# A segment-wise memory attention: read-outs in four 32-row pieces, score products in two 64-row pieces, and the memory update as two accumulated products

**Profiler page.** How to read it: one execution, slowest core, us unless ns; L and a number is a source line. 1 busy time by engine, 2 the same in 40 slices (tenths; PEclk the granted TensorE clock), 3 DMA queues, 4 the chain that set the end, 5 groups by cost and what they waited for, 6 DMA issues and landing times. The chain is left out here.

```text
span 1139.5 us, 24541 instructions; the slowest of 8 cores (1133.5 to 1139.5 us)
## 1 busy us (share of the span) xinstructions
PE 1004.7 (88%) x9466; PEld 665.0 (58%) x9466; DVE 781.1 (69%) x1569; ACT 648.2 (57%) x1422; POOL 367.2 (32%) x635
## 2 busy tenths in 40 slices
PE   4999977899989859888779999999998688889997
PEld 2454425676666424444457868686876365457885
DVE  4436325589999636899638888899988645475653
ACT  3334237776666548989856656666554144227763
POOL 2433422022344126798611031212121245242000
PEclk9999997999999979999989999999999968989999
DMA  8402600000000050000020000100000061003651
GB/s 272 141 1 83 212 1 1 1 2 1 2 1 2 1 194 1 1 1 1 1 81 2 2 2 3 39 2 2 2 2 2 3 208 38 1 2 119 196 156 48
DMA packets 13452, 52.20 MB, mean 46 GB/s; under 512 B 2635, under 2 KB 2891, under 8 KB 10008
## 3 DMA queue, kind: packets, MB, share of 16 engines
q1 hardware_dynamic: 12904, 47.49, 12.8%
q10 hardware_dynamic: 432, 3.15, 0.9%
HBM read 49.58 MB, written 1.05 MB: 44 GB/s over the span
## 5 line engine op out<-in xcount | busy, mean ns | idle before, releaser
L643 ACT ACTIVATE x_probs<-x_banks,x_ntop 128x77 f32<-128x77 f32 x256 | 79.2, 335 | 22.5 <-DVE x_ntop L525 22.5
L1297 POOL TENSOR_TENSOR a_rs<-a_mv,all_eps 128x1 f32<-128x1 f32 x16 | 3.0, 190 | 204.0 <-DVE a_mv L1346 204.0
L1102 PE MATMUL f_banks<-store_first,f_qxT 128*128 128x512 bf16 x128 | 41.6, 409 | 21.9 <-ACT f_qxT L1038 21.9
L1112 PE MATMUL f_banks<-store_store,f_qhT 128*128 128x512 bf16 x256 | 57.9, 379 | 2.3 <-DVE all_x L1023 1.5
L2084 DVE TENSOR_TENSOR store_store<-store_store 128x1024 bf16<-128x1024 f32 x30 | 37.2, 1241 | 28.0 <-ACT store_store L2134 27.9
L643 ACT ACTIVATION_READ_ACCUMULATOR x_probs<-x_banks,x_ntop 128x1 f32 x256 | 55.1, 215 | 0.0
L987 DVE SCALAR_TENSOR_TENSOR f_hid<-f_banks,store_scale,f_b 128x512 f32<-128x512 f32 x64 | 45.3, 745 | 13.4 <-DMA f_b<-in_b_f 8.9
L1638 PE MATMUL a_banks<-a_xh,store_wh 128*128 128x128 bf16 x512 | 50.4, 222 | 3.2 <-ACT a_v L1531 1.8
L2389 PE MATMUL l_banks<-all_x,store_store 128*128 128x256 bf16 x384 | 48.4, 277 | 4.2 <-DVE all_x L2112 3.2
L1638 PE MATMUL a_banks<-a_xl,store_wh 128*128 128x128 bf16 x512 | 50.5, 222 | 0.0
L1638 PE MATMUL a_banks<-a_xh,store_wl 128*128 128x128 bf16 x512 | 50.2, 221 | 0.0
(11 more groups left out here) (380 smaller groups left out, 3027.5 us busy)
## 6 DMA issues: line engine op xcount, KB each, us to landing
store_store<-in_w_f SPq DMA_DIRECT2D x32, 512.0 KB, 4.6
store_store<-in_w_f SPq DMA_DIRECT2D x8, 1024.0 KB, 15.0
all_x<-in_x SPq DMA_DIRECT2D x16, 256.0 KB, 3.2
store_store<-in_w_x SPq DMA_DIRECT2D x4, 1024.0 KB, 9.4
store_store<-in_w_a ACTq DMA_DIRECT2D x3, 1024.0 KB, 11.0
store_store<-in_w_x0q SPq DMA_DIRECT2D x1, 1024.0 KB, 8.1
store_store<-in_w_x0k SPq DMA_DIRECT2D x1, 1024.0 KB, 10.8
store_store<-in_w_x0v SPq DMA_DIRECT2D x1, 1024.0 KB, 13.0
```

What stands on the lines that cost most here:

```text
L643: e = nc.scalar.activation(probs[:, p, h], psS(j)[:, n], ACT.Exp, bias=ntop[:, p, h:h + 1], accum_out=total[:, p, h:h + 1])
L1102: mm = nc.tensor.matmul(psH(n), qxT[:, p, c, :], ffn.up(c)[:, n * D:(n + 1) * D], start=c == 0, stop=c == DC - 1)
L1112: mm = nc.tensor.matmul(psY, qhT[:, p, c, :], ffn.down(c), start=c == 0, stop=c == FC - 1)
```

**Old kernel.**

| what | value |
|---|---|
| median of 3 runs | 1141.67 us (1141.2 to 1142.63) |
| the profiled execution: its own time | 1141.28 us |
| its span on the slowest core | 1139.5 us |
| TensorE matmuls busy | 1004.7 us (88%), 9466 instructions |
| TensorE weight loads busy | 665.0 us (58%) |
| VectorE busy | 781.1 us (69%) |
| ScalarE busy | 648.2 us (57%) |
| GpSimd busy | 367.2 us (32%) |
| granted TensorE clock, mean of core 0 | 0.950 |

**Task.**

```python
def _infini_attention(x, W_q, W_k, W_v, W_o, beta_param):      # second layer, B=2, T=2048, D=512
    # H = 16 heads of dk = 32, S = 32 segments of SEG = 64 tokens, Qs, Ks, Vs: (S, B, H, 64, 32)
    def step(carry, qkv):
        M, z = carry                                    # (B, H, 32, 32) and (B, H, 32)
        q, k, v = qkv
        sq = _sigma(q)                                  # elu(q) + 1
        denom_q = jnp.sum(sq * z[:, :, None, :], axis=-1, keepdims=True) + EPS
        A_mem = jnp.matmul(sq, M) / denom_q
        scores = jnp.matmul(q, jnp.swapaxes(k, -2, -1)) * inv_sqrt_dk
        scores = jnp.where(causal, -jnp.inf, scores)
        A_dot = jnp.matmul(jax.nn.softmax(scores, axis=-1), v)
        A_s = beta * A_mem + (1.0 - beta) * A_dot
        sk = _sigma(k)
        denom_k = jnp.sum(sk * z[:, :, None, :], axis=-1, keepdims=True) + EPS
        V_prev = jnp.matmul(sk, M) / denom_k
        M_new = M + jnp.einsum('bhtk,bhtv->bhkv', sk, v - V_prev)
        z_new = z + jnp.sum(sk, axis=-2)
        return ((M_new, z_new), A_s)
    (M, z), outs = jax.lax.scan(step, (M0, z0), (Qs, Ks, Vs))
```

**Modification.**

`memory` is kept as four heads below each other in 128 rows and 33 columns a chunk. A read-out is sixteen matmuls of 32 rows, one a head, in place of four of 128 rows. A score product is two matmuls of 64 rows and 128 columns in place of one of 128 rows and 256 columns. The denominators are negated, so that v_prev comes out negative, and the update multiplies sigma(k) first by v and then by minus v_prev into the same PSUM sums; the difference on VectorE is gone, and so is the tile `v`. The addition to `memory` is one instruction in place of four. The stages are put in another order on three engines, and the PSUM banks are dealt out anew.

```diff
-        self.memory = ph.sb("memory", [P, DC, HC * (DK + 1)])
+        self.memory = ph.sb("memory", [P, DC, DK + 1])
...
-        self.kdiag = self.kdiag_flat.rearrange("p (b c s g t) -> p b c s g t", b=2, c=DC, s=2, g=HC)
+        self.kdiag = self.kdiag_flat.rearrange("p (b c s g t) -> p b c s g t", b=2, c=DC, s=2, g=2)
...
-        v = ph.sb("v", [P, 2, D])
+        minus_beta = ph.sb("minus_beta", [P, H])
...
-        psT, psA, psB, psP = ps[:, 0], ps[:, 1], ps[:, 2], ps[:, 5]
-        psS = ps[:, 3:5].rearrange("p b n -> p (b n)")
-        psM = (ps[:, 6:8].rearrange("p b (c n) -> p (b c) n", c=2)[:, :, 0:HC * (DK + 1)]
-               .rearrange("p c (g n) -> p c g n", g=HC))
+        psT, psA, psP, psB = ps[:, 0], ps[:, 1], ps[:, 6], ps[:, 7]
+        psS = ps[:, 2:4].rearrange("p b n -> p (b n)")
+        psR = [ps[:, first:first + HC, 0:DC * (DK + 1)].rearrange("p g (c n) -> p g c n", c=DC) for first in (4, 2)]
+        psU = ps[:, 4, 0:DC * (DK + 1)].rearrange("p (c n) -> p c n", c=DC)
...
 # VectorE, read_memory(s)
-                    nc.vector.tensor_scalar(flat_den, psM[:, :, :, DK], 1e-6, None, ALU.add).then_inc(den_ready, 1)
+                    nc.vector.tensor_scalar(flat_den, psR[s][:, :, :, DK], 1e-6, -1.0, ALU.add, ALU.mult).then_inc(den_ready, 1)
...
-                    nc.vector.tensor_tensor(vd[here, p, :, 0:DK], heads(v[here, p]), heads(v_prev[here]),
-                                            ALU.subtract).then_inc(vd_ready, 1)
...
 # VectorE, remember(s)
-                    for g in range(HC):
-                        r = slice(g * DK, (g + 1) * DK)
-                        block = memory[r].rearrange("p c (g n) -> p c g n", g=HC)[:, :, g]
-                        nc.vector.tensor_tensor(block, psM[r, :, g], block, ALU.add).then_inc(m_ready, 1)
+                    nc.vector.tensor_tensor(memory[:], psU, memory[:], ALU.add).then_inc(m_ready, 1)
...
-            run_stages(dve, [(4, shift), (3, read_memory(0)), (5, low_a), (4, sums), (3, remember(0)), (2, sigma_q),
-                             (1, low_xn), (0, statistics), (4, combine), (3, read_memory(1)), (2, sigma_k),
+            run_stages(dve, [(4, tops), (3, read_memory(0)), (4, shift), (5, low_a), (3, remember(0)), (2, sigma_q),
+                             (4, sums), (1, low_xn), (0, statistics), (2, sigma_k), (3, read_memory(1)), (4, combine),
                              (5, residual), (3, remember(1)), (1, once(context_weights)),
                              (10, each(low_inner)), (6, finish(choose_last))])
...
 # ScalarE: the copies of k into kdiag become a stage of their own, spread_k; keep_v writes into vd
-                    nc.scalar.copy(kdiag[r, p, :, :, g], psB[r].rearrange(halves, c=DC, s=2)).then_inc(k_read, 1)
+                    nc.scalar.copy(kdiag[r, p, :, :, g % 2], psB[r].rearrange(halves, c=DC, s=2)).then_inc(k_read, 1)
...
-                nc.scalar.copy(v[:, p], psA).then_inc(v_ready, 1)
+                nc.scalar.copy(vd[:, p, :, 0:DK], heads(psA)).then_inc(v_ready, 1)
...
-            run_stages(act, [(3, keep_sk), (5, high_a), (4, exponentials), (2, keep_q), (4, keep_pT), (1, high_xn),
-                             (2, keep_k), (2, keep_v), (0, normalise), (3, once(high_context)), (5, each(high_w2)),
+            run_stages(act, [(3, keep_sk), (5, high_a), (2, keep_q), (4, exponentials), (2, keep_k), (1, high_xn),
+                             (4, keep_pT), (2, spread_k), (2, keep_v), (0, normalise), (3, once(high_context)), (5, each(high_w2)),
...
 # TensorE, read_memory(s)
                     if s == 0:
-                        freed(pe, m_ready, t, 2 * HC, 2 * HC, back=1)
+                        freed(pe, m_ready, t, 2, 2, back=1)
+                        freed(pe, mixed_ready, t)
+                        freed(pe, x_added, t, back=3)
+                        reached(pe, k_read, t, HC, HC)
                     else:
-                        reached(pe, m_ready, t, HC, 2 * HC)
+                        reached(pe, m_ready, t, 1, 2)
+                        freed(pe, pT_ready, t, 2, 2, back=1)
                     for c in range(DC):
-                        mm = nc.tensor.matmul(psM[:, c].rearrange("p g n -> p (g n)"),
-                                              skq[:, p, c, 2 * s:2 * s + 2], memory[:, c], start=True, stop=True)
+                        for g in range(HC):
+                            r = slice(g * DK, (g + 1) * DK)
+                            mm = nc.tensor.matmul(psR[s][:, g, c], skq[r, p, c, 2 * s:2 * s + 2], memory[r, c],
+                                                  start=True, stop=True)
...
 # TensorE, sum_update(s)
-                    for h in range(H):
-                        c, g = divmod(h, HC)
-                        mm = nc.tensor.matmul(psM[g * DK:(g + 1) * DK, c, g], sk[r, p, h * DK:(h + 1) * DK],
-                                              vd[r, p, h], start=True, stop=True)
+                    for c in range(DC):
+                        for h in range(c * HC, (c + 1) * HC):
+                            g = h % HC
+                            nc.tensor.matmul(psU[g * DK:(g + 1) * DK, c], sk[r, p, h * DK:(h + 1) * DK],
+                                             vd[r, p, h], start=True, stop=False)
+                        for h in range(c * HC, (c + 1) * HC):
+                            g = h % HC
+                            mm = nc.tensor.matmul(psU[g * DK:(g + 1) * DK, c, 0:DK], sk[r, p, h * DK:(h + 1) * DK],
+                                                  v_prev[r, h * DK:(h + 1) * DK], start=False, stop=True)
...
 # TensorE, local_scores
                 for c in range(DC):
-                    for s in range(2):
-                        mm = nc.tensor.matmul(psS[rows[s], c * HC * SEG:(c + 1) * HC * SEG], qT[:, p, c, rows[s]],
-                                              kdiag[:, p, c, s], start=False, stop=c % 2 == 1)
+                    for half, r in enumerate(rows):
+                        for s in range(2):
+                            mm = nc.tensor.matmul(psS[rows[s], (half * DC + c) * P:(half * DC + c + 1) * P],
+                                                  qT[r, p, c, rows[s]], kdiag[r, p, c, s], start=False, stop=c == DC - 1)
...
-            run_stages(pe, [(3, turn_sk), (3, read_memory(0)), (5, turn_a), (2, queries), (4, turn_probs), (3, sum_update(0)),
-                            (1, turn_xn), (2, keys), (4, attend), (3, read_memory(1)), (2, values),
+            run_stages(pe, [(3, turn_sk), (3, read_memory(0)), (5, turn_a), (2, queries), (3, sum_update(0)), (2, keys),
+                            (1, turn_xn), (4, turn_probs), (2, values), (3, read_memory(1)), (4, attend),
                             (5, out_projection), (3, sum_update(1)), (3, local_scores)])
```

**Forecast.** TensorE was taken to bound the stage; minus 0.85, plus 0.8, plus 0.1 and minus 0.1 to 0.3 us gave about zero a tile, minus 3 to plus 5 us in all. Forecast 1142 us, range 1130 to 1175.

**After the run.** The kernel now needs 0.58% more time.

The change is slower than the kernel before: 1149.16 us against 1142.15 us, a ratio of 1.0058 with a 95% interval of 1.004 to 1.0076. That is about 6.6 us by the ratio, which leaves out one of the four executions after the change, of 1206 us, in which the cores of one die ran at a lower granted clock.

The account below looks back on a forecast made before the run.

Parts of the forecast that it names:

- TensorE bounds the stage, VectorE does not: Middle stretch: TensorE busy 60.00 of 60.00 us, so only its work counts; about 3 us a tile off VectorE is off the path.
- Score products, minus 0.85 us a tile: Score products on TensorE: four pieces side by side instead of two, 1.95 us becoming about 1.1 us.
- The update with twice its matmuls, plus 0.8 us a tile: Update of memory on TensorE: twice its matmuls, 0.46 us for 32 recorded ones, twice a tile.
- Read-outs, plus 0 to 0.2 us a tile: Read-outs on TensorE: 32 small matmuls for 8; if four row groups load at once, about 1.0 to 1.15 us.
- Small waits in front of the updates that go away, minus 0.1 to 0.3 us a tile: TensorE ahead of the updates: less VectorE work removes at most small waits, 0.1 to 0.3 us a tile.
- About zero a tile, times 16, is the whole change: Whole stage of 16 tiles: the terms sum to about zero a tile, or minus 3 to plus 5 us in all.
- The strongest way to a slower end: Read-outs: row groups' weight loads go one after another, 5 us a tile, 1220 us in all; half overlapped, about 1170 us.

Follow-up runs that it names:

- one product: The changed kernel in its new order, with the update as one product again and v minus v_prev added on VectorE: 1146.39 us, ratio 1.0062 to before.

**Why the prediction was right in its range and wrong in its reason.**

The main cause of the 6.6 us is TensorE's clock in the first and last steps of the stage. The new order of the stage lists leaves TensorE idle there at other places than before, and the granted clock then falls from 1.00 to 0.50 for several us. The start of a tile's score products marks the tile: the last interval between two marks grew from 15.63 to about 18.7 us, the first from 17.28 to 19.9 us on average, and on the two cores whose clock stayed at 1.00 the first was 17.45 and 17.46 us. With 22 matmuls whose results nobody reads put into idle time of TensorE in the changed kernel, the intervals were 15.1 and 17.5 us and the kernel took 1142.66 us instead of 1149.16. With the order of before and all else changed it took 1139.34 us, and with the new order alone, put into the kernel before, 1146.22 against some 1142 us.

A smaller part is waiting. From the first turn of x (the first transposed input of the stage) to the first mark the eight cores took 3.3 us more on average. On four of them the granted clock of this stretch was as high as before (0.88 to 0.89, before 0.86 to 0.88) and the stretch 29.6 to 29.9 us long, so about 2.4 us of it is waiting; on the other four the clock was 0.83 and the stretch 31.3 to 31.5 us. The stretches ahead of this one and behind the last mark were 1.3 us shorter each, which offsets the 2.4 us; why they were is open.

The forecast was no change, 1142 us with a range of 1130 to 1175 us, and somewhat more chance for slower than for faster. That the measured time lies in the range is in part luck: the upper part of the range was there for weight loads that go half or wholly one after another, which did not happen, and not for the clock.

- **TensorE bounds the stage, VectorE does not.** Right for full steps, wrong for the first and last ones, where TensorE waits for VectorE's chain (after the change 2.34 us in the first step and 1.74 us in the last). TensorE is busy 60.00 of 60.00 us in a middle stretch before and after; VectorE fell there from 53.66 to 45.49 us, and the full step went from 19.31 to 19.32 us.
- **Score products, minus 0.85 us a tile, as four pieces of 64 rows by 64 columns run side by side.** Right: 1.95 to 1.10 us.
- **The update with twice its matmuls, plus 0.8 us a tile.** Somewhat high. One update went from 0.38 to 0.42 us (start to the next start) to 0.69 us, which is plus 0.58 for two.
- **Read-outs, plus 0 to 0.2 us a tile, if the weight loads of four row groups run at once.** Right: 1.07 to 1.09 us each, and plus 0.14 us a tile from start to start. The 32 weight loads of 32 rows by 128 columns take 0.98 us from the first start to the last end, as 8 loads of 128 rows did. In the trace they start in fours, the four within 0.03 us and each load 0.18 to 0.19 us long, one four every 0.11 us. The Trainium skill, "TensorE: Matmul & The Clock Gate", section "LDWEIGHTS (loading the stationary operand)", says that a load's time goes by columns and not by rows. By that rule, as an estimate, 32 loads in a row would take four times as long as 8. The trace agrees with the rule for one load (0.18 to 0.19 us against 0.19 us for a load of 128 rows), and the loads of the four row groups run side by side.
- **Small waits in front of the updates that go away, minus 0.1 to 0.3 us a tile.** Wrong, this term is nothing. In the full steps of before there was no such wait: TensorE was busy 220.00 of 220.00 us from 640 to 860 us, and the only waits ahead of updates between the first marks were 0.24 and 0.62 us long. The three terms on TensorE sum to minus 0.13 us a tile as measured, and this went into the seams between kinds of matmul, for instance 0.59 us instead of 0.49 from the turn of sigma(k) to the read-out behind it.
- **About zero a tile, times 16, is the whole change.** This step failed. A full tile did stay even to 0.01 us, but partly by terms that were off and cancelled (the update 0.2 us too high, the waits 0.1 to 0.3 us that were not there). Nor did the terms as written give the plus 5 us at the upper end: they add up to minus 5.6 to plus 0.8 us over 16 tiles. Above all it took all steps for full ones. The rows were taken from a full step, and the order of the lists, which the diff changes on three engines, was not followed through the steps in which queries, keys, values or the output projection are missing. There the projections no longer cover VectorE's chain: in the first step the wait before the second update went from 0.37 to 2.34 us, since the values now stand before the read-out and not behind it. And the sum had no term for the clock: it fell to 0.50 for some 10 us in the last step on every core, and for 3.4 to 10 us about the first interval on six of eight.
- **The strongest way to a slower end: row groups that load one after another, 1170 to 1220 us.** Did not happen, as the read-outs show. The outcome was slower by another way, and small.

What stays open: why the clock falls on one core and not on another, and how long it stays down. Before the change, waits of 1.74 and 1.85 us in the last step left it at 1.00. After the change, with the same wait of 2.34 us in the first step, it fell on six cores and stayed up on two; in the changed kernel with the old order, four cores fell in the last step and four did not, at the same work.

**What to carry to other kernels.**

When stages are put in another order in a software pipeline, read the first and last steps as well as a full one: a stage that covers a wait in a full step may be missing there. An idle stretch of TensorE can cost more than its length, by the clock behind it; a few matmuls that nobody reads are a cheap test of whether it does (here 22 of them took 6.5 us off). And the small float32 matmuls of this kernel in row groups run side by side, their weight loads too, so that a sum by groups and not by count gave their time (1.09 us for 32 recorded ones).

**What the runs showed of the hardware.**

- Sixteen float32 matmuls of 32 rows, 128 columns of weights and 33 of data take 1.09 us in four row groups, as long as four of 128 rows and 132 columns (1.07 us).
- Sixteen of 64 rows, 64 columns of weights and 128 of data take 1.10 us, where eight of 128 rows and 256 columns took 1.95 us.
- The granted clock fell to 0.50 behind a single wait of 1.74 us, within 0.8 us of its end, and stayed there for some 10 us (last step after the change, every core). It did not fall with waits of 1.74 and 1.85 us (same step before). With a wait of 2.34 us it fell on six cores of eight (first step after the change). Waits of this size are a risk, not a rule.
- Shortening the work of a full step can cost time elsewhere: with one product, 0.3 to 0.6 us less a tile, the wait in the first step grew to 3.00 us, and on seven of eight cores the clock fell in the first interval and again in the second.
